# Attention's value products of two steps placed side by side, with a fourth probability buffer

## The chip, the cores and the metric

The kernel runs on the 8 cores of one Trainium2 chip, one launch for all of them. Each core computes 512 of the 4,096 rows of the result. The metric is the device time in microseconds (us) of the slowest core, as a median of several runs. A profile of one execution shows what each engine did: TensorE (PE; its weight loads are PEld), VectorE (DVE), ScalarE (ACT), GpSimd (POOL), and the DMA queues.

## The reference

Two sequences of 2,048 rows of 256 numbers go through attention, a mixture of experts, a gated product and the mixture of experts again, each behind a layer norm and added to its input. The change is in the attention:

```python
qkv = sn_dense(batch, W_qkv, u_qkv, sigma_qkv)          # weights scaled by an estimated norm
q, k, v = jnp.split(qkv, 3, axis=-1)                    # 16 heads of 16
att = jnp.einsum('bhqd,bhkd->bhqk', q, k) * scale
att = jnp.where(causal[None, None] == 0, big_neg, att)
att = jax.nn.softmax(att, axis=-1)
x = jnp.einsum('bhqk,bhkd->bhqd', att, v)
...
x = x + attention(layernorm(x)); x = x + ffn(layernorm(x))
x = x + gated(layernorm(x));     x = x + ffn(layernorm(x))
```

## The kernel before

Four cores share a sequence; a core's 512 queries are every fourth row, so that all cores have the same causal work. The keys are cut into 16 blocks of 128 rows (j = 0 to 15). Heads are taken in four groups of four (g = 0 to 3). One **step** k of the attention loop is one key block of one group: `STEPS` lists 16 steps for each of the first three groups (steps 0 to 47) and, for the last group, 8 steps for its first 256 queries (48 to 55) and 16 for the other 256 (56 to 71). Since early queries don't see late keys, the columns of a step shrink by 32 with each j: 512 at j = 0, 32 at j = 15 (256 at most in the last group).

A step consists of these parts:

- `scores(k, r)` on TensorE, r = 0, 1: keys by queries of two heads into PSUM tile ps2. In the first eight steps of a group each r has its own two banks and waits (`s_ex2`) for the exponential of the step before that read them. From j = 8 on, and in the last group, a step is "joined": both r go to ps2[j % 2], and wait for the exponentials two steps back.
- the exponentials on ScalarE (L868, one for each r; L863, one for a joined step): `pr[k % PRING]` <- exp(ps2). They wait for the scores (`s_s2`) and, through `s_pv`, for the value product that read this buffer `PRING` steps ago.
- the mask of the diagonal on GpSimd (L704), on pr.
- `values(k)` on TensorE (L1119, in the last group L1122): probabilities by values, four heads in four strips of 32 columns of the array, accumulated in PSUM over the steps of a group. On the chip each of the four fp32 matmuls is two passes, so that the trace has eight loads and eight matmuls for a step. It waits for the mask (`s_msk`) or the exponentials. At the end of a group VectorE copies the sums (L1436), and the first `values` of the next group waits for that.

The softmax needs the largest score of each query before its exponentials. For this a second stream runs in the same loop, one group ahead: `max_item(i)` multiplies queries by 512 keys (L1076) into a ring of three PSUM banks, and VectorE takes the maximum of each (L1417; with the causal mask L1414). `SLOTS[k]` says which items are in step k: 4, 4, 4, 3, 3, 4, 2, 3, 2, 3, 2, 1, 2, 1, 1, 2 for the 16 steps of groups 0 and 1; in group 2 they end with step 41. One item of a group is the "turn": TensorE turns the maxima round, ScalarE copies them (L842) and issues a DMA (L844) that puts them into the queries as an extra row, for which the next group's first scores wait.

TensorE's order is written out by hand: scores of step k with up to two items between and behind the two r, the value product of step k - `LAG` (`LAG` is 2), and the rest of the items. In a few steps ScalarE and GpSimd also split the expert weights of the later stage (L758 and L637, `PREP`), and TensorE projects finished groups (`project_out`, L957 to L959). Behind the loop come the experts, which TensorE does in three matmuls for each product (high and low parts).

Of the kernel before, what the change touches and what calls it, by code (L numbers as in the profile page):

```python
# [6 lines left out]
P = 128  # L7
B, N, D = 2, 2048, 256
# [5 lines left out]
CH = 512  # L14
# [10 lines left out]
BPART = 32  # L25
# [11 lines left out]
HPG = 4  # L37
# [58 lines left out]

QB = QN // KT
LAG = 2
PRING = 3
MINW = 256  # L100
HALF = QN // 2
HT = QT // 2
# [51 lines left out]
def step_cols(k):  # L154
    _, j, lo, hi = STEPS[k]
    w0 = max(QB * j, lo)
    return w0, min(w0, hi - MINW // 2)


def joined(k):  # L160
    return step_cols(k)[0] >= STEPS[k][3] - MINW


def masked(k):

    _, j, lo, hi = STEPS[k]
    return lo <= QB * j < hi


def masks_through(k):  # L170
    return sum(masked(i) for i in range(k + 1))
# [54 lines left out]
def build(nc, xk_in, xq_in, krow_in, live_in, wqkv_in, uqkv_in, sqkv_in, wproj_in, uproj_in, sproj_in,  # L226
          wffn_in, wd_in, b13_in, b2_in, gb_in, bd_in, out):
    f32, f32r, bf16 = mybir.dt.float32, mybir.dt.float32r, mybir.dt.bfloat16
# [9 lines left out]
    with ctx:  # L238
        def sb(name, shape, dt=f32, stack=ctx):
            return stack.enter_context(nc.sbuf_tensor(name, shape, dt))  # L240
# [17 lines left out]
        gb = sb("gb", [P, HT, EXP])  # L258
        rev = sb("rev", [P, HT, EXP])
        gate = [sb(f"gate{i}", [P, HT, 3 * BPART]) for i in range(2)]  # L260
        b2_raw = sb("b2_raw", [3 * BPART, D])
        b2 = sb("b2", [3 * BPART, D], f32r)
        lg = sb("lg", [P, HT, EXP])
        lgt = sb("lgt", [EXP, HALF])
# [29 lines left out]
        def two(stack, name, raw_shape, dt_raw=f32, dt=f32r):  # L294
# [3 lines left out]
            at.close()  # L298
            return raw, stack.enter_context(nc.sbuf_tensor(f"{name}_lo", raw_shape, dt))

        sil = [sb(f"sil{i}", [P, KC, HALF]) for i in range(2)]
        hf = [sb(f"hf{i}", [P, KC, HALF]) for i in range(2)]
        wd_hi = sb("wd_hi", [P, KC, GW], f32r)
# [64 lines left out]

        pro = ExitStack()
        xt = [[sb(f"xt{i}{h}", [P, KC, CH], f32r, pro) for h in range(2)] for i in range(XTR)]
        copies = ExitStack()
# [7 lines left out]
        wp_raw = sb("wp_raw", [P, NG, D], f32, pro)  # L381
        pro.close()
        prob = ExitStack()
        pr = [sb(f"pr{i}", [P, HPG, CH], f32, prob) for i in range(PRING)]
        prob.close()
        for e in (7, 8, 0, 1):
            expert_weights(e, ctx)
# [224 lines left out]
        def _(pool):  # L612
# [86 lines left out]
            for k in range(NSTEP):  # L699
                j = STEPS[k][1]  # L700
                if masked(k):
                    pool.wait_ge(s_ex2, 2 * k + 2)
                    block_ = pr[k % PRING][:, :, QB * j:QB * j + QB]
                    pool.affine_select(out=block_, in_=block_, compare_op=ALU.is_ge, fill=0.0, base=SEEN,  # L704
# [35 lines left out]
        def _(act):  # L740
# [113 lines left out]
            act.wait_ge(s_sig, 16)  # L854
            for k in range(NSTEP):
                g, j, _, end = STEPS[k]
                w0, _ = step_cols(k)
                if k >= PRING:
                    act.wait_ge(s_pv, k - PRING + 1)
                if joined(k):  # L860
                    act.wait_ge(s_s2, 2 * k + 2)
                    both = ps2[j % 2][:, :, :].rearrange("p r (s c) -> p (r s) c", c=MINW)
                    act.activation(pr[k % PRING][:, :, w0:end], both[:, :, w0 - end + MINW:MINW],  # L863
                                   ACT.Exp, scale=exp_scale[:, 0:1]).then_inc(s_ex2, 2)
                else:
                    for r in range(2):
                        act.wait_ge(s_s2, 2 * k + r + 1)
                        act.activation(pr[k % PRING][:, 2 * r:2 * r + 2, w0:CH], ps2[r][:, :, w0:CH],  # L868
                                       ACT.Exp, scale=exp_scale[:, 0:1]).then_inc(s_ex2, 1)
# [84 lines left out]
        def _(pe):  # L954
# [124 lines left out]
            def scores(k, r):  # L1079
                g, j, _, end = STEPS[k]  # L1080
                _, c0 = step_cols(k)
                if j == 0 and r == 0:
                    pe.wait_ge(s_m[g], 16)

                if joined(k):
                    if r == 0:
                        pe.wait_ge(s_ex2, 2 * (k - 1) + (not joined(k - 1)))
                elif j > 0:
                    pe.wait_ge(s_ex2, 2 * (k - 1) + r + 1)
                elif k > 0:  # L1090
                    pe.wait_ge(s_ex2, 2 * (k - 1 + r))
                keys_ = kp[0:ROWS, HPG // 2 * g + r, j * P:(j + 1) * P]
                if joined(k):

                    to = ps2[j % 2][:, r, :].rearrange("p (s c) -> p s c", c=MINW)[:, :, c0 - end + MINW:MINW]
                    mm = pe.matmul(to, keys_, qp[g % RING][0:ROWS, r:HPG:2, c0:end], start=True, stop=True)  # L1096
                else:
                    for s in range(2):
                        mm = pe.matmul(ps2[r][:, s, c0:CH], keys_, qp[g % RING][0:ROWS, query_place(2 * r + s), c0:CH],  # L1099
                                       start=True, stop=True)  # L1100
                if not joined(k):
                    mm.then_inc(s_s2, 1)
                elif r == 1:
                    mm.then_inc(s_s2, 2)

            def values(k):
                g, j, lo, end = STEPS[k]
                w0, _ = step_cols(k)
                if masked(k):
                    pe.wait_ge(s_msk, masks_through(k))  # L1110
                else:
                    pe.wait_ge(s_ex2, 2 * k + 2)
                if j == 0 and g > 0 and k != LAST0:
                    pe.wait_ge(s_oc, g)
                for h in range(HPG):
                    lhs = vt[:, j, VW * (HPG * g + h):VW * (HPG * g + h) + 32]
                    rows = slice(32 * h, 32 * h + 32)
                    if g < NG - 1:
                        mm = pe.matmul(po[rows, w0:CH], lhs, pr[k % PRING][:, h, w0:CH], start=(j == 0), stop=(j == KT - 1))  # L1119
                    else:  # L1120
                        to = po_b if lo == 0 else po
                        mm = pe.matmul(to[rows, w0 - lo:HALF], lhs, pr[k % PRING][:, h, w0:end],  # L1122
                                       start=(j == 0), stop=(end == QB * (j + 1)))
                mm.then_inc(s_pv, 1)
# [47 lines left out]
            for k in range(NSTEP + LAG):  # L1172
                items = SLOTS[k] if k < NSTEP else []

                early = [i for i in items if STREAM[i] != (NG - 1, "turn")][:2]
                if k < NSTEP:
                    scores(k, 0)
                    for i in early[:1]:
                        max_item(i)
                    scores(k, 1)  # L1180
                    for i in early[1:]:
                        max_item(i)
                if k in HALF_OUT_AT:
                    if HALF_OUT_AT[k] == 0:

                        pe.wait_ge(s_mts, NG)
                    project_out(0, [HALF_OUT_AT[k]])
                if k == LN0_TR:
                    transposes(NSEQ)
                if k >= LAG:  # L1190
                    values(k - LAG)
                for i in items[len(early):]:
                    max_item(i)
# [572 lines left out]
```

## Time and profile before

| | us |
|---|---|
| median of 3 runs | 401.81 (401.77 to 402.06) |
| the profiled execution | 400.7 |
| its span on the slowest core (core 7) | 399.0 |
| spans of the 8 cores | 397.1 to 399.0 |
| TensorE, matmuls busy | 369.4 (93%) |
| VectorE / ScalarE / GpSimd busy | 269.2 / 223.3 / 152.0 |
| attention loop, first scores to last value product | from about 82.6 to 204.5 |

The profiled time holds the span and some 1.7 us around it. Times within the span count from the first instruction. Busy shares are means over stages with different limits, so a stage is read by itself. Matmuls overlap: what one adds to the time is the distance from its start to the next one's start, not its duration. In a row of the timeline, instructions of one line that follow each other are merged ("x8"), with the time from the first one's start to the last one's end.

### The profile page before, as it was taken

What the parts mean: (1) busy time and instruction counts of PE and PEld (TensorE: products, weight loads), DVE (VectorE), ACT (ScalarE), POOL (GpSimd) and SP (SyncE); (2) the same over time, 40 slices, a digit from 0 to 9 for tenths busy, and PEclk for the clock granted to TensorE, in tenths of its full rate; (3) what the DMA queues carried; (4) which work ended last, traced back from release to release, by engine and by line L of the source; (5) the groups of instructions that cost most, each with busy time, mean ns of one, the idle gap of its engine ahead of it and who ended that gap; (6) DMA issues with size and microseconds to landing.
All of it is one profiled execution on the core that took longest, in us unless ns stands there. A gap on an engine that the chain in (4) does not pass through costs nothing.

```text
span 399.0 us, 7494 instructions; the slowest of 8 cores (397.1 to 399.0 us)
## 1 busy us (share of the span) xinstructions
PE 369.4 (93%) x2778; PEld 300.1 (75%) x2778; DVE 269.2 (67%) x659; ACT 223.3 (56%) x391; POOL 152.0 (38%) x219
## 2 busy tenths in 40 slices
PE   0569899999999999999999999999999999999996
PEld 0357777765464555554479999999999999999996
DVE  2366756798988989927336787586956769475443
ACT  1747545257767777768866763635345463553331
POOL 6547034054523553462157492031332314323231
PEclk9989999779999999999999999999999999999999
DMA  7856648369812002012036000000000000000000
GB/s 164 200 183 197 226 139 180 71 161 230 164 40 81 1 3 81 2 51 110 0 95 240 0 2 2 0 2 2 1 2 2 0 2 1 2 2 26 2 2 26
DMA packets 14203, 26.89 MB, mean 67 GB/s; under 512 B 3293, under 2 KB 7752, under 8 KB 13768
## 3 DMA queue, kind: packets, MB, share of 16 engines
q1 hardware_dynamic: 13558, 26.24, 23.9%
q8 instruction: 22, 0.36, 0.4%
q10 hardware_dynamic: 610, 0.18, 0.3%
q14 instruction: 13, 0.11, 0.1%
HBM read 19.01 MB, written 5.78 MB: 62 GB/s over the span
## 4 chain that ended last, share of the span: by engine, by line
PE 71%; DVE 13%; ACT 6%; DMA 4%; issue 3%; SPq 1%; POOL 0%; ACTq 0%; DVEq 0%
PE ps L957 8%; PE ps L958 8%; PE ps L959 8%; PE bank L1076 8%; PE bank L1119 6%; PE bank L957 5%; PE ps L1096 5%; PE bank L959 5%; PE bank L958 5%; DMA xs<-xk_in 4%; PE ps L1099 4%; DVE part L1417 3%; PE bank L1122 2%; DVE hf L1663 1%; ACT pr L863 1%
## 5 line engine op out<-in xcount | busy, mean ns | idle before, releaser
L957 PE MATMUL ps<-xtf,whi 128*128 128x256 f32 x320 | 91.2, 285 | 1.4 <-DVE hf L1663 1.4
L958 PE MATMUL ps<-xtf,whi 128*128 128x256 f32 x320 | 90.5, 283 | 0.0
L959 PE MATMUL ps<-xtf,w_lo 128*128 128x256 f32 x320 | 90.5, 283 | 0.0
L737 POOL TENSOR_TENSOR hh<-hf,hh 128x512 fp32r<-128x512 f32 x30 | 39.4, 1313 | 105.7 <-ACT hh L933 105.7
L1076 PE MATMUL bank<-kp,qp 97*128 97x512 f32 x144 | 59.9, 450 | 3.2 <-DVE part L1417 1.8
L957 PEld LDWEIGHTS ps<-xtf,whi 128*128 128x128 f32 x320 | 61.2, 191 | 2.1 <-POOL w_lo L637 1.0
L933 ACT ACTIVATE hh<-hf 128x512 fp32r<-128x512 f32 x40 | 25.3, 632 | 66.7 <-DVE hf L1663 66.6
L958 PEld LDWEIGHTS ps<-xtf,whi 128*128 128x128 f32 x320 | 61.2, 191 | 0.0
L959 PEld LDWEIGHTS ps<-xtf,w_lo 128*128 128x128 f32 x320 | 61.2, 191 | 0.0
L1417 DVE TENSOR_REDUCE part<-bank 128x1 f32<-128x512 f32 x84 | 53.4, 684 | 6.7 <-PE bank L1076 6.5
L1663 DVE SCALAR_TENSOR_TENSOR hf<-ps,b,sil 128x256 f32<-128x256 f32 x80 | 34.9, 478 | 33.7 <-PE ps L959 20.6
L868 ACT ACTIVATE pr<-ps,exp_scale 128x1024 f32<-128x1024 f32 (+7 forms) x48 | 42.0, 925 | 16.5 <-PE ps L1099 16.4
L637 POOL TENSOR_TENSOR w_lo<-w_raw,whi 128x256 fp32r<-128x256 f32 x60 | 45.0, 772 | 5.4 <-ACT whi L758 5.2
L863 ACT ACTIVATE pr<-ps,exp_scale 128x1024 f32<-128x1024 f32 (+7 forms) x48 | 38.0, 802 | 14.9 <-PE ps L1096 14.1
L957 PE MATMUL bank<-whi,hh 128*128 128x256 f32 x160 | 45.9, 287 | 0.0
L1076 PEld LDWEIGHTS bank<-kp,qp 97*128 97x128 f32 x144 | 27.6, 200 | 23.7 <-DVE part L1417 13.8
L958 PE MATMUL bank<-w_lo,hh 128*128 128x256 f32 x160 | 45.3, 283 | 0.0
L959 PE MATMUL bank<-whi,hh 128*128 128x256 f32 x160 | 45.2, 283 | 0.0
L1583 DVE SCALAR_TENSOR_TENSOR x<-bank,gate,x 128x256 f32<-128x256 f32 x80 | 34.8, 476 | 14.8 <-PE bank L959 14.8
L704 POOL TENSOR_SCALAR_AFFINE_SELECT pr<-pr 128x128 f32<-128x128 f32 x64 | 20.9, 330 | 62.3 <-ACT pr L868 38.3
L1414 DVE CUSTOM_DVE_ANT_0 bank<-bank,mask_max 128x512 f32<-128x512 f32 x60 | 40.4, 712 | 4.4 <-PE bank L1076 4.2
L923 ACT ACTIVATE sil<-ps,b 128x256 f32<-128x256 f32 x80 | 33.3, 468 | 17.0 <-PE ps L959 16.9
(222 smaller groups left out, 696.8 us busy)
## 6 DMA issues: line engine op xcount, KB each, us to landing
w_raw<-wffn_in SPq DMA_DIRECT2D x10, 768.0 KB, 8.4
k_split<-kst SPq DMA_DIRECT2D x8, 512.0 KB, 3.6
kp<-k_split SPq DMA_DIRECT2D x6, 512.0 KB, 15.1
xs<-xk_in SPq DMA_DIRECT2D x4, 512.0 KB, 13.9
qp<-q_split SPq DMA_DIRECT2D x24, 64.0 KB, 3.9
kp<-kst SPq DMA_DIRECT2D x24, 64.0 KB, 2.1
kp<-k_split SPq DMA_DIRECT2D x3, 384.0 KB, 7.3
q_split<-kst SPq DMA_DIRECT2D x2, 512.0 KB, 3.2
```

The lines of the kernel that those rows point to most:

```text
L637: pool.tensor_tensor(piece_of(wlo, wd_lo, piece), piece_of(wraw, wd_raw, piece), piece_of(whi, wd_hi, piece).bitcast(f32), ALU.subtract).t ...
L737: pool.tensor_tensor(hh[u % HRING][1][:, :, :], hf[u % 2][:, :, :], hh[u % HRING][0][:, :, :].bitcast(f32), ALU.subtract).then_inc(s_hlo, 1)
L863: act.activation(pr[k % PRING][:, :, w0:end], both[:, :, w0 - end + MINW:MINW], ACT.Exp, scale=exp_scale[:, 0:1]).then_inc(s_ex2, 2)
L868: act.activation(pr[k % PRING][:, 2 * r:2 * r + 2, w0:CH], ps2[r][:, :, w0:CH], ACT.Exp, scale=exp_scale[:, 0:1]).then_inc(s_ex2, 1)
L957: pe.matmul(out_ap, lh, rh, start=start, stop=False)
L958: pe.matmul(out_ap, lh, rl, start=False, stop=False)
L959: return pe.matmul(out_ap, ll, rh, start=False, stop=stop)
L1076: pe.matmul(psum[:, :], qp[g % RING][0:MROW, query_place(h), s * P:(s + 1) * P], kp[0:MROW, (HPG * g + h) // 2, c * CH:(c + 1) * CH], star ...
L1414: dve.tensor_tensor_reduce(out=ring[i % RING][:, :], in0=ring[i % RING][:, :], in1=mask_max[:, :], scale=1.0, scalar=-3e38, op0=ALU.add, o ...
L1417: dve.tensor_reduce(part[g % 2][:, h, s, c:c + 1], ring[i % RING][:, :], AX.X, ALU.max).then_inc(s_mx, 1)
L1583: i = dve.scalar_tensor_tensor(xs_, py[u % 2][:, t * D:(t + 1) * D], gate[ph % 2][:, t, e:e + 1], xs_, ALU.mult, ALU.add)
L1663: i = dve.scalar_tensor_tensor(hf[u % 2][:, k, :], ps2[u % 2][:, 1, k * HALF:(k + 1) * HALF], b13[:, 1, KC * e + k:KC * e + k + 1], sil[u ...
```

## The change

TensorE's loop does no value product in even steps and two in odd ones from step 3 on: those of steps k - 3 and k - 2. The probabilities of a step are so needed for up to one step longer, and `PRING` goes from 3 to 4. The fourth buffer is a new tile, `pr_last`. SBUF space for it comes from the expert biases' raw tile `b2_raw`, which now lies over the tiles of the experts' stage (`sil`).

```diff
 LAG = 2
-PRING = 3
+PRING = 4
...
-        b2_raw = sb("b2_raw", [3 * BPART, D])
...
+        biases = ExitStack()
+        b2_raw = sb("b2_raw", [3 * BPART, D], f32, biases)
+        biases.close()
...
+        pr_last = sb("pr_last", [P, HPG, CH])
...
-        pr = [sb(f"pr{i}", [P, HPG, CH], f32, prob) for i in range(PRING)]
+        pr = [sb(f"pr{i}", [P, HPG, CH], f32, prob) for i in range(PRING - 1)] + [pr_last]
...
-                if k >= LAG:
+                if k > LAG and k % 2:
+                    values(k - LAG - 1)
                     values(k - LAG)
```

TensorE's order before, in steps 38 and 39 (the same in steps 6, 7 and 22, 23 with other tiles; L1099 are scores, L1076 items of the maxima, L1119 value products; x3 are the other three heads):

```order
L1099 MATMUL ps2_0<-qp2,kp 128x320 [waits s_ex2]
L1099 MATMUL ps2_0<-qp2,kp 128x320
L1076 MATMUL bank6<-kp,qp0 128x512 [waits s_mx]
L1099 MATMUL ps2_1<-qp2,kp 128x320 [waits s_ex2]
L1099 MATMUL ps2_1<-qp2,kp 128x320
L1076 MATMUL bank7<-kp,qp0 128x512 [waits s_mx]
L1119 MATMUL bank4<-pr0,vt 32x384 [waits s_msk]
L1119 MATMUL bank4<-pr0,vt 32x384 x3
L1099 MATMUL ps2_0<-qp2,kp 128x288 [waits s_ex2]
L1099 MATMUL ps2_0<-qp2,kp 128x288
L1076 MATMUL bank5<-kp,qp0 128x512 [waits s_mx]
L1099 MATMUL ps2_1<-qp2,kp 128x288 [waits s_ex2]
```

And in the changed kernel, from the same place (lines lie four further on: L1103 are the scores, L1080 the items, L1123 the value products):

```order
L1103 MATMUL ps2_0<-qp2,kp 128x320 [waits s_ex2]
L1103 MATMUL ps2_0<-qp2,kp 128x320
L1080 MATMUL bank6<-kp,qp0 128x512 [waits s_mx]
L1103 MATMUL ps2_1<-qp2,kp 128x320 [waits s_ex2]
L1103 MATMUL ps2_1<-qp2,kp 128x320
L1080 MATMUL bank7<-kp,qp0 128x512 [waits s_mx]
L1103 MATMUL ps2_0<-qp2,kp 128x288 [waits s_ex2]
L1103 MATMUL ps2_0<-qp2,kp 128x288
L1080 MATMUL bank5<-kp,qp0 128x512 [waits s_mx]
L1103 MATMUL ps2_1<-qp2,kp 128x288 [waits s_ex2]
L1103 MATMUL ps2_1<-qp2,kp 128x288
L1080 MATMUL bank6<-kp,qp0 128x512 [waits s_mx]
```

The product of step 36 (384 columns), which stood between the scores of steps 38 and 39, is gone from there; it comes behind these rows, next to that of step 37.

In the last group there are no items of the maxima. TensorE's order before, around steps 62 to 64 (L1096 are joined scores, L1122 value products):

```order
L1122 MATMUL bank4<-pr1,vt 32x256 [waits s_ex2]
L1122 MATMUL bank4<-pr1,vt 32x256 x3
L1096 MATMUL ps2_0<-qp0,kp 128x512 [waits s_ex2]
L1096 MATMUL ps2_0<-qp0,kp 128x512
L1122 MATMUL bank4<-pr2,vt 32x256 [waits s_ex2]
L1122 MATMUL bank4<-pr2,vt 32x256 x3
L1096 MATMUL ps2_1<-qp0,kp 128x2x224 [waits s_ex2]
L1096 MATMUL ps2_1<-qp0,kp 128x2x224
```

And in the changed kernel (L1100 and L1126):

```order
L1126 MATMUL bank4<-pr0,vt 32x256 [waits s_ex2]
L1126 MATMUL bank4<-pr0,vt 32x256 x3
L1126 MATMUL bank4<-pr1,vt 32x256 [waits s_ex2]
L1126 MATMUL bank4<-pr1,vt 32x256 x3
L1100 MATMUL ps2_0<-qp0,kp 128x512 [waits s_ex2]
L1100 MATMUL ps2_0<-qp0,kp 128x512
L1100 MATMUL ps2_1<-qp0,kp 128x2x224 [waits s_ex2]
L1100 MATMUL ps2_1<-qp0,kp 128x2x224
```

Two products stand together and, behind them, the scores of two steps. The other engines' instructions and DMAs keep their order; at the loop's start one exponential loses its wait for a buffer.

## Rows read from the trace of the kernel before

**Rows 1.** Busy time by stretch (PE, PEld, DVE, ACT, POOL; clock; DMA share; GB/s).

```profile
120.26:151.62 31.36, 30.93 (x217) 17.18 (x217) 27.73 (x64) 23.48 (x37) 13.84 (x27) 1.00 0.08 27
...
176.48:204.60 28.12, 27.36 (x280) 14.31 (x280) 12.47 (x21) 22.54 (x30) 7.10 (x21) 1.00 0.16 58
204.60:399.00 194.40, 189.18 (x1556) 186.15 (x1556) 128.16 (x321) 92.68 (x189) 69.89 (x71) 1.00 0.07 21
```

**Rows 2.** Timeline, TensorE, steps 34 and 35 (start, duration, engine, line, tiles, shape).

```profile
152.05 0.16 PEld L1119 LDWEIGHTS bank<-pr,vt 128*32 128x32 f32 x8 [0.25 <-issue]
152.05 1.07 PE L1119 MATMUL bank<-pr,vt 128*32 128x512 f32 x8
...
153.05 0.73 PE L1076 MATMUL bank<-kp,qp 97*128 97x512 f32 x2
...
153.62 0.55 PE L1099 MATMUL ps<-qp,kp 98*128 98x416 f32 x2
...
154.00 0.39 PE L1076 MATMUL bank<-kp,qp 97*128 97x512 f32 x1
...
154.24 0.54 PE L1099 MATMUL ps<-qp,kp 98*128 98x416 f32 x2
...
154.61 0.39 PE L1076 MATMUL bank<-kp,qp 97*128 97x512 f32 x1
...
154.93 1.01 PE L1119 MATMUL bank<-pr,vt 128*32 128x480 f32 x8
```

**Rows 3.** Timeline, TensorE, the value product of 32 columns and what follows.

```profile
178.65 0.27 PE L1119 MATMUL bank<-pr,vt 128*32 128x32 f32 x8
178.85 0.62 PE L1096 MATMUL ps<-qp,kp 98*128 98x384 f32 x2
```

**Rows 4.** Timeline, TensorE and ScalarE, step 22 and the first scores of 23.

```profile
129.97 0.46 PE L1099 MATMUL ps<-qp,kp 98*128 98x320 f32 x2
130.26 0.40 PE L1076 MATMUL bank<-kp,qp 97*128 97x512 f32 x1
...
130.52 1.48 ACT L868 ACTIVATE pr<-ps,exp_scale 128x640 f32<-128x640 f32 x2 [0.67 <-PE ps L1099]
...
131.89 0.42 ACT L758 ACTIVATE whi<-w_raw 128x256 fp32r<-128x256 f32 x1
...
131.97 0.53 PE L1099 MATMUL ps<-qp,kp 98*128 98x288 f32 x2
```

**Rows 5.** Timeline, VectorE, between the second and third group.

```profile
146.50 3.87 DVE L1417 TENSOR_REDUCE part<-bank 128x1 f32<-128x512 f32 x6 [0.25 <-PE bank L1076]
```

**Rows 6.** Timeline, ScalarE, after the second group's turn.

```profile
142.85 0.42 ACT L877 ACTIVATE b<-b_raw 96x256 fp32r<-96x256 f32 x1 [0.60 <-ACT mneg_t L842]
143.17 0.62 ACT L881 ACTIVATE ah<-rdb 128x512 fp32r<-128x512 f32 x1
143.69 0.92 ACT L863 ACTIVATE pr<-ps,exp_scale 128x384 f32<-128x384 f32 x2
```

**Rows 7.** Timeline, GpSimd and TensorE, end of the third group.

```profile
170.93 1.14 POOL L704 TENSOR_SCALAR_AFFINE_SELECT pr<-pr 128x128 f32<-128x128 f32 x1 [0.50 <-ACT pr L863]
172.03 1.27 POOL L713 TENSOR_TENSOR rdb<-osb,rdb 128x512 f32<-128x512 f32 x1
...
173.62 0.48 PE L1119 MATMUL bank<-pr,vt 128*32 128x160 f32 x8 [0.52 <-POOL pr L704]
```

**Rows 8.** Timeline, TensorE and ScalarE, wide steps of the last group's second half.

```profile
194.79 0.64 PE L1122 MATMUL bank<-pr,vt 128*32 128x256 f32 x8
...
194.98 4.42 ACT L863 ACTIVATE pr<-ps,exp_scale 128x1024 f32<-128x1024 f32 x4 [0.82 <-PE ps L1096]
...
196.02 0.64 PE L1122 MATMUL bank<-pr,vt 128*32 128x256 f32 x8
```

**Rows 9.** Timeline, ScalarE and TensorE, between the last group's halves.

```profile
186.62 3.13 ACT L863 ACTIVATE pr<-ps,exp_scale 128x1024 f32<-128x1024 f32 x3
...
187.78 0.73 PE L1096 MATMUL ps<-qp,kp 98*128 98x512 f32 x2 [0.22 <-ACT pr L863]
```

**Rows 10.** Waits of TensorE's matmuls from 88 to 206 (total, times, longest).

```profile
PE ps L1096 <- ACT pr L863: 0.6, 3, 0.2
```

## The prediction

> **What bounds the kernel now.** I looked first at the table by stretches [rows 1]. The attention loop's second group of four heads takes 31.36 us with TensorE busy 30.93, VectorE 27.73 and ScalarE 23.48. The last group, done in two halves (176.48 to 204.60), takes 28.12 us with TensorE at 27.36, ScalarE at 22.54 and VectorE at 12.47. So TensorE is the first limit in both; behind it stands VectorE in the first three groups and ScalarE in the last. The distance to that second limit caps any gain: at most 3.6 us in a group, 5.6 us in the last one. After 204.60 TensorE is busy 189.18 of 194.40 us on work that the change doesn't touch. Its first matmuls wait for the loop's last sums and its late weight loads and splits are issued behind the loop's last steps, so I let what the loop gains or loses reach the end one for one. The granted clock is 1.00 in all three rows.
>
> Then I read TensorE in order of time [rows 2]. A maximum's matmul among its like takes 0.24 us to the next start (154.00 to 154.24). The one ahead of a value product takes 0.32 (154.61 to 154.93), and the two maxima behind one take 0.57 (153.05 to 153.62) instead of 0.48. The value product of step 32, 512 columns, holds TensorE for 1.00 us (152.05 to 153.05); that of step 47, 32 columns, for 0.20 [rows 3]. A line through these two is 0.053 us per 32 columns and a rest of 0.15 us that doesn't depend on the columns. **A visit to the value products thus has a fixed price**: 0.08 on entry, 0.15 inside and 0.09 on leaving, 0.32 to 0.33 us.
>
> **What the change removes.** Two value products that stand together pay this price once. There are 72 steps, so 36 pairs, and 36 x 0.33 = 11.9 us of TensorE's time goes if the second product streams on behind the first. No trace of before has two steps' products in a row. The nearest row is inside one product: every product is two passes over the columns, and the eight weight loads of both passes lie within 0.16 us while the matmuls go on for 1.07 [rows 2]. The upper bound is 0.33 saved, the lower one zero. I take 0.33, since the second product uses the same four column strips as the pass before it.
>
> The Trainium skill says in "TensorE: Matmul & The Clock Gate", Part 3 (What overlaps and what doesn't), that a weight load overlaps a running matmul only when it aims at other rows of the array. All eight loads here aim at the same 128 rows, and the trace shows the last four beside the first pass. By that rule the second product's loads would stand in the open; the trace speaks against it.
>
> **What the change moves.** It adds no instruction. An even step has no value product any more, and an odd step has two. The fourth probability buffer keeps ScalarE from waiting: exponentials of step k need the value product of step k - 4 to be done, which stands ahead of the scores of step k in TensorE's own order; so the buffer's wait costs nothing. The moved bias tile lies where only the later stage writes, long after its last reader: zero. VectorE, ScalarE, GpSimd and the DMA queues keep their order. What is lost is **cover**. Before, the value product stood between the scores of step k and those of k+1, which need the exponentials of step k to free their PSUM banks. I walked through the steps with the durations of the trace, stretch by stretch.
>
> *Steps 0 to 7 of a group.* Each pair of heads' scores waits for its own exponential of the step before. Step 22: scores at 129.97, first exponential 0.55 later, the two take 1.48 us [rows 4], so the banks come back about 1.4 and 2.1 us after 129.97 (0.55, then half or all of 1.48, and about 0.1 for the overlap of two exponentials and the release). Before, the next scores stood 2.00 us later (131.97), with the product in between. Without it TensorE has only two score groups (0.29 each, 129.97 to 130.26) and two maxima, 2 x 0.29 + 2 x 0.24 = 1.06 us, so it waits 0.34, and 0.19 more at the second pair of heads, which is 0.53 against 0.33 saved: minus 0.15 to 0.20. Steps 20/21, with three and four maxima, cover more: about 0.39 waited, minus 0.06. At steps 2/3 VectorE is behind already, and three PSUM banks hold at most 1.8 us of maxima (0.6 each [rows 5]) while two wide products take 1.8 us plus entry and exit; VectorE runs dry, minus 0.2 in the first group. ScalarE's weight copies, 0.42 us [rows 4], come behind the even step's exponentials and fall under the pair of products. Sum over three groups: 3 x (-0.06 - 0.15) - 0.2 = -0.8.
>
> *Steps 8 to 11.* Here scores alternate between two banks and need exponentials two steps back, which the pair of products covers. In the pair of steps 8/9 the walk meets no wait, so the whole 0.33 stays, in three groups +1.0. In that of 10/11 VectorE's maxima are as dense as TensorE's work (banks come free 0.2 us late), +0.2, in two groups +0.4.
>
> *The change of groups.* VectorE sets the pace: six maxima in a row from 146.50 [rows 5]. Around 142 to 145 ScalarE's queue (the transposed maxima with their DMA issue, a bias copy, the scaled outputs) delays the exponential of step 29 to 143.69 [rows 6]. Step 28's product lay under that wait; paired with step 29's it comes after it, -0.2, and the walk through steps 30 to 35 gives +0.15. In the first change ScalarE has no such queue, +0.35. Together +0.3.
>
> *The end of the third group.* The product of step 43 waits for GpSimd, whose mask of step 42 takes 1.14 and the product behind it 1.27 us [rows 7]. That chain begins with the exponential of step 42 and keeps its time; behind it three visits less bring +0.55.
>
> *The last group.* In the wide steps of the second half the period is 1.23 us (products 194.79 and 196.02) and ScalarE's exponentials come 1.1 us apart or less [rows 8]; with pairs TensorE wants 2 x 1.23 - 0.33 = 2.13 for two steps, and ScalarE, at 1.04 an exponential when it is full [rows 9], stretches every other pair to 2.3. Steps 60 to 65, three pairs at 0.33: +1.0. Steps 66/67 wait for the exponential of step 65 about as long as they save: 0. Steps 68 to 71: +0.7, one visit less and the scores of step 71 ahead of two more products. First half: the pair of steps 50/51 waits 0.4 for the exponential of step 49, 52 to 55 save 0.3 twice, +0.5. Steps 56 to 59: ScalarE is full (three exponentials 186.62 to 189.75, [rows 9]) and TensorE waited for it; the product of step 56 that stood before the scores of step 59 now comes after, -0.3. Together +1.9.
>
> Sum: -0.8 + 1.4 + 0.3 + 0.55 + 1.9 = 3.3 us gained of the profiled 400.7, so 397.4; the median shown is 401.81, 1.1 us above that execution, and the same 3.3 us from it make **398.5 us**. Of 11.9 us saved on TensorE, some 8.6 are lost again to waits for ScalarE, VectorE and GpSimd.
>
> **Rivals.**
>
> *More of the saving stays.* If the waits in steps 0 to 7 come out half as long, as ScalarE gets its scores earlier than my walk says, 12 pairs give back 0.25 each, 3 us: 395.5. For it speaks that VectorE and ScalarE have 3.6 to 5.6 us of room in each stretch [rows 1]; against it, that the exponential chain is a plain sum of rows.
>
> *Slower.* Place: from an even step to the odd one behind it, steps 2 to 7 and 18 to 23 and 34 to 39. Mechanism: ScalarE's weight copy (0.42) stands ahead of the odd step's exponentials. In my walk the pair of products hides these. Where the second products wait for the masks behind them, or the next even step for the banks, each of 9 pairs and the three changes of groups pays the copy of 0.42, 12 x 0.42 = 5.0 us: 398.5 + 5.0 = 403.5. It decides from the point at which ScalarE's work for two steps (at steps 20/21 four exponentials of about 0.85, an estimate between the 0.74 of 640 columns [rows 4] and the 1.04 of 1024 [rows 9], and two copies: 4.2 us) exceeds TensorE's pair (4.9 us in the walk): 0.7 us of room. For it speaks that VectorE's dry spells add to the same pairs; against it, this room.
>
> *The saving isn't there.* If the second product pays half the fixed price (its weight loads, 0.16, in the open), 36 pairs save 0.17 less. Where TensorE is the limit, some 20 of the 36, that is 3.3 us: no change, 401.8. The skill's rule above is this case; the trace's loads speak against it.
>
> **How the numbers follow.** The forecast has a chance of 0.53, with 397.0 to 400.9 as its own range (its end terms by a third either way, and the price saved between half and whole); more of the saving has 0.12; no change 0.13; slower 0.22. A measurement of this kernel can tell about 0.2% (0.8 us) from no change. So faster 0.65, within 0.2% 0.13, slower 0.22. The range reaches from the first rival to near the second, 395.5 to 403.0, and leaves out about 0.2.
>
> **What would show it.** Right: a second product starts within 0.45 us of the first's second pass, and the entry and exit gaps appear 36 times instead of 72; TensorE waits for ScalarE's exponentials (lines of the exponentials as releasers of scores) at odd steps up to 7 of each group, 0.3 to 0.5 us per pair, where before its scores waited 0.6 us in the whole loop [rows 10]; VectorE shows longer single idle stretches, 0.6 to 0.8 us; the last group shrinks from 28.1 us to about 26.2, the first three by about 1.5 together. Wrong: the loop's first three groups longer than before by more than 1 us; weight loads of the second product that start only after the first has drained; a time behind 204.60 that doesn't move along with the loop's end.

## The result, and the profile after

The changed kernel takes 404.51 us where the kernel before, run beside it, takes 402.06 (medians of 17 runs each): a ratio of 1.0054, 95% interval 1.0038 to 1.0070. It is slower by 2.4 us, 0.5%. The forecast was 398.5, and the range ended at 403.0. One run in each 17 lay in a slower state, and the ratio leaves it out. The profiled execution took 405.14 us; its spans are 399.2 to 403.3, core 7 the slowest again.

The first view is the table by stretches of core 7, cut at the last value products of the second and third group, and from the loop's end on (PE, PEld, DVE, ACT, POOL; clock; DMA share; GB/s).

```profile
121.42:153.73 32.31, 30.90 (x219) 17.58 (x218) 27.31 (x64) 23.03 (x37) 13.87 (x27) 1.00 0.09 26
153.73:184.53 30.80, 29.05 (x212) 17.29 (x212) 19.99 (x46) 20.33 (x33) 13.86 (x26) 0.94 0.20 65
...
208.84:403.30 194.46, 189.26 (x1556) 186.24 (x1556) 128.15 (x321) 92.65 (x189) 69.92 (x71) 1.00 0.06 21
```

Against [rows 1] the second group is 0.95 longer (32.31 for 31.36) although TensorE has eight visits less in it. The stretch behind the loop is as long as before (194.46 for 194.40), so what the loop loses reaches the end one for one. And the third group has a mean clock of 0.94: TensorE ran for a while at its lower level, 1.2 GHz in place of 2.4. In the kernel before the clock stays at 1.00 from the loop's first value products to its end.

**The saving is there.** TensorE's timeline of core 7, steps 19 and 21, two pairs of value products:

```profile
126.19 1.87 PE L1123 MATMUL bank<-pr,vt 128*32 128x512 f32 x16
127.99 0.50 PE L1080 MATMUL bank<-kp,qp 97*128 97x512 f32 x1
...
131.44 0.96 PE L1123 MATMUL bank<-pr,vt 128*32 128x448 f32 x8
132.21 0.88 PE L1123 MATMUL bank<-pr_last,vt 128*32 128x416 f32 x8
133.02 0.73 PE L1080 MATMUL bank<-kp,qp 97*128 97x512 f32 x2
```

The second product starts 0.77 us behind the first (131.44 to 132.21). At 0.053 us per 32 columns the first one's 448 columns are worth 0.74; of the fixed 0.33 only 0.03 is paid again. It is 0.03 in 34 of the 36 pairs of core 1, whose clock holds; the pair of steps 42 and 43 waits for GpSimd's mask, and the last pair has 0.21.

**VectorE runs dry behind it.** VectorE's timeline of core 7 in the same group (the bracket is the idle time and what ended it):

```profile
126.21 1.29 DVE L1422 TENSOR_REDUCE part<-bank 128x1 f32<-128x512 f32 x2
128.53 3.71 DVE L1422 TENSOR_REDUCE part<-bank 128x1 f32<-128x512 f32 x6 [1.03 <-PE bank L1080]
133.56 0.70 DVE L1419 CUSTOM_DVE_ANT_0 bank<-bank,mask_max 128x512 f32<-128x512 f32 x1 [1.32 <-PE bank L1080]
...
138.28 1.29 DVE L1422 TENSOR_REDUCE part<-bank 128x1 f32<-128x512 f32 x2 [0.77 <-PE bank L1080]
```

While 1.8 us of products run TensorE makes no maxima, and VectorE eats up the three banks and stands still for 1.03, 1.32 and 0.77 us. In the kernel before, VectorE's waits for the maxima in the second group were these (total, times, longest):

```profile
DVE part L1417 <- PE bank L1076: 1.5, 4, 0.6
...
DVE bank L1414 <- PE bank L1076: 1.0, 2, 0.5
```

and in the changed kernel these:

```profile
DVE part L1422 <- PE bank L1080: 2.3, 3, 1.0
DVE bank L1419 <- PE bank L1080: 1.7, 2, 1.3
```

2.5 us have become 4.0, in five longer stops instead of six.

**TensorE's clock falls in the loop, at two places.** The first is the end of the third group. TensorE, GpSimd and VectorE of core 2:

```profile
176.64 0.48 PE L1123 MATMUL bank<-pr_last,vt 128*32 128x160 f32 x8 [1.18 <-POOL pr_last L708]
...
178.11 0.41 PE L961 MATMUL bank<-wph,ah 128*128 128x256 f32 x1
178.32 0.41 PE L962 MATMUL bank<-wpl,ah 128*128 128x256 f32 x1
```

```profile
173.83 0.31 POOL L708 TENSOR_SCALAR_AFFINE_SELECT pr<-pr 128x128 f32<-128x128 f32 x1 [0.65 <-ACT pr L867]
174.10 2.22 POOL L717 TENSOR_TENSOR rdb<-osb,rdb 128x512 f32<-128x512 f32 x1
176.28 0.31 POOL L708 TENSOR_SCALAR_AFFINE_SELECT pr_last<-pr_last 128x128 f32<-128x128 f32 x1
```

```profile
173.84 1.36 DVE L1506 SCALAR_TENSOR_TENSOR wpl<-wp_raw,scl,wph 128x1024 fp32r<-128x1024 f32 x1
```

GpSimd's product took 1.27 us before [rows 7]. Now it starts 0.26 us behind a VectorE product of 1.36 (the low part of the output weights) and takes 2.22. The mask that stands behind it comes late, and TensorE stands still for 1.18 us before the value product that waits for the mask. In the kernel before, the same VectorE product ran beside the mask of step 42 (the one of 1.14 in [rows 7]) and was over before GpSimd's product began:

```profile
170.62 1.27 DVE L1501 SCALAR_TENSOR_TENSOR wpl<-wp_raw,scl,wph 128x1024 fp32r<-128x1024 f32 x1
```

The table by stretches of the changed kernel, core 2:

```profile
175.00:177.20 2.20, 1.02 (x17) 0.39 (x18) 0.20 (x1) 1.20 (x4) 1.85 (x3) 1.00 0.02 4
177.20:180.60 3.40, 3.40 (x27) 2.81 (x28) 0.00 (x0) 1.10 (x3) 2.07 (x4) 0.50 0.09 11
```

TensorE is busy 1.02 of 2.20 us, and from 177.2 to 180.6 its clock stands at 0.50: a matmul of 256 columns takes 0.21 us to the next start (178.11 to 178.32), where at full clock it takes 0.12 (the last rows of e10 below). Four of the eight cores (2, 5, 6, 7) show this; their third group takes 30.7 to 30.9 us, that of the others 29.4. The others have the same idle stretch and no fall.

The second place is the change between the last group's halves. TensorE of core 0, and its stretches:

```profile
185.25 0.24 PE L1126 MATMUL bank<-pr_last,vt 128*32 128x32 f32 x8
186.00 0.73 PE L1100 MATMUL ps<-qp,kp 98*128 98x512 f32 x2 [0.51 <-ACT pr L867]
187.53 0.86 PE L1100 MATMUL ps<-qp,kp 98*128 98x512 f32 x2 [0.79 <-ACT pr L867]
188.19 0.41 PE L961 MATMUL bank<-wph,ah 128*128 128x256 f32 x1
```

```profile
185.00:188.00 3.00, 1.70 (x21) 0.99 (x21) 1.50 (x2) 3.00 (x4) 0.00 (x0) 1.00 0.00 0
188.00:191.40 3.40, 3.40 (x24) 1.87 (x22) 2.15 (x5) 2.02 (x3) 0.00 (x0) 0.50 0.02 5
```

Scores of two wide steps stand side by side here, with no value product between them (e4 below has one there), and each waits for ScalarE, which is busy for all of the first three us. Five cores (0, 3, 4, 5, 6) fall, and their second half takes 19.2 us; that of the others takes 17.7. Only core 1 has neither fall. From the first matmul of the maxima, at 64.7, to the last value product it takes 140.8 us, as long as the cores of the kernel before whose clock comes back as early at the loop's start (140.6 to 140.9).

### The profile page after: what moved, and what is told of

It reads as the page before. It is cut to its first block, busy times and chain, and to the rows that moved or that the text cites. A ratio compares the mean times of both kernels' runs of the same rounds, so it can differ in the third digit from the quotient of the medians.

```text
span 403.3 us, 7493 instructions; the slowest of 8 cores (399.2 to 403.3 us)
## 1 busy us (share of the span) xinstructions
PE 369.9 (92%) x2778; PEld 306.1 (76%) x2778; DVE 268.2 (67%) x659; ACT 221.0 (55%) x391; POOL 151.9 (38%) x219
## 4 chain that ended last, share of the span: by engine, by line
PE 68%; DVE 14%; ACT 7%; DMA 5%; issue 4%; SPq 1%; POOL 1%; ACTq 0%; DVEq 0%
PE ps L961 8%; PE ps L962 8%; PE ps L963 8%; PE bank L1080 7%; PE bank L1123 5%; PE bank L961 5%; PE bank L963 5%; PE bank L962 5%; DMA xs<-xk_in 5%; PE ps L1103 4%; PE ps L1100 4%; DVE part L1422 3%; ACT pr L867 2%; PE bank L1126 2%; DVE hf L1668 1%
## 5 line engine op out<-in xcount | busy, mean ns | idle before, releaser
L1080 PE MATMUL bank<-kp,qp 97*128 97x512 f32 x144 | 60.5, 459 | 3.7 <-DVE part L1419 1.9
L1080 PEld LDWEIGHTS bank<-kp,qp 97*128 97x128 f32 x144 | 28.3, 203 | 23.9 <-DVE part L1422 11.2
L872 ACT ACTIVATE pr<-ps,exp_scale 128x1024 f32<-128x1024 f32 (+5 forms) x36 | 32.4, 953 | 17.6 <-PE ps L1103 17.5
L867 ACT ACTIVATE pr<-ps,exp_scale 128x1024 f32<-128x1024 f32 (+5 forms) x36 | 29.6, 844 | 15.0 <-PE ps L1100 14.3
L708 POOL TENSOR_SCALAR_AFFINE_SELECT pr<-pr 128x128 f32<-128x128 f32 x48 | 14.9, 310 | 56.8 <-ACT pr L872 34.1
```

What stands on the lines that cost most here:

```text
L1080: pe.matmul(psum[:, :], qp[g % RING][0:MROW, query_place(h), s * P:(s + 1) * P], kp[0:MROW, (HPG * g + h) // 2, c * CH:(c + 1) * CH], star ...
```

## The experiments

The theory (A in the expectations): outside the two places the pairs cost what VectorE's dry spells take and win where it isn't needed; the two idle stretches drop the clock, and each fall costs 1.5 us. Rivals: the fourth buffer and the moved bias tile cost something; ScalarE or TensorE itself, not VectorE, eats the saving; the clock falls for the loop as a whole and not at places.

All kernels stand in one table. A stage is the distance between the last value products of two groups, worked out core by core; where cores fall in two sets, both are given. The first group isn't shown: at its start the clock is still at the lower level, on some cores for 3.4 us longer, and on these the group takes 1.2 us more in both kernels; like for like the pairs cost 0.3 there.

| kernel | ratio to before (95%) | group 2 | group 3 | first half | second half |
|---|---|---|---|---|---|
| before | 1 | 31.37 | 29.28 | 7.16 | 18.46 |
| after | 1.0054 (1.0038 to 1.0070) | 32.31 | 29.38; 30.7 to 30.9 on 4 cores | 6.61 | 17.69; 19.2 on 5 |
| e1, buffer alone | 0.9997 (0.9983 to 1.0011) | 31.39 | 29.33 | 7.16 | 18.46 |
| e2, pairs of steps 0 to 39 | 1.0055 (1.0035 to 1.0075) | 32.32 | 29.82 | 7.16 | 18.46 |
| e3, all but four pairs | 1.0033 (1.0013 to 1.0053) | 32.32 | 29.48; 32.1 to 32.3 on 2 | 6.94 | 16.93 |
| e4, last group alone | 0.9968 (0.9952 to 0.9984) | 31.39 | 29.32 | 7.06 | 16.94 |
| e5, after, one wait more | 1.0014 (0.9999 to 1.0030) | 32.31 | 28.97 | 6.61 | 17.69; 19.2 on 5 |
| e6, singles, half scan | one time, 396.09 us | 30.81 | 28.37 | 7.16 | 18.46 |
| e7, pairs, half scan | one time, 397.50 us | 30.94 | 27.97; 29.44 on 1 | 6.60 | 17.70; 19.2 on 7 |
| e8, chosen pairs and the wait | 0.9948 (0.9924 to 0.9972) | 31.25 | 28.76 | 7.06 | 16.93 |
| e9, both places mended | 0.9984 (0.9967 to 1.0001) | 32.32 | 28.98; 30.45 on 2 | 6.94 | 16.93 |
| e10, the pairs 54 and 56 alone | 1.0044 (1.0027 to 1.0060) | 31.38 | 29.33 | 6.82 | 19.23; 20.76 on 3 |

**e1: the fourth buffer and the moved bias tile, no pairs.** The same edit, with another list `PAIRED` (the even steps whose product is put off to stand with the next one), makes e2 to e4, e6 and e8 to e10.

```diff
+PAIRED = ()
+VALUES_AT = [[i for i in range(NSTEP) if k == i + LAG + (i in PAIRED)] for k in range(NSTEP + LAG)]
...
-                if k > LAG and k % 2:
-                    values(k - LAG - 1)
-                    values(k - LAG)
+                for i in VALUES_AT[k]:
+                    values(i)
```

> The four probability buffers and the moved bias tile, with every value product in its old place. Theory A (the loss comes from the pairs' order: VectorE runs dry at the changes of groups, and TensorE idles long enough at two places for its clock to fall): the same as before, 402.0 us within 0.2%, second group 31.3 to 31.4 us from its first group's last value product to its own. Rival (the new place of the tiles costs something, in bank or port conflicts): about 404, the same extra 0.9 us in the second group.

401.87 us against 402.07, and every stage as before within 0.05. The buffer and the tile cost nothing; the loss lies in the order of the products.

**e2: pairs in the first groups, of steps 0 to 39.**

```diff
+PAIRED = range(0, 40, 2)
```

> Pairs only in steps 0 to 39, single value products from step 40 on, so that both places where the clock fell are as before. Theory A: the second group takes 32.3 us as in the changed kernel, the first 0.3 to 0.6 more than before, the rest as before: +1.3 to 1.6 us, 403.4, and no fall of the clock after 95 us on any core. Rival (the clock alone makes the loss): the same as before, 402.0.

404.61 us, 1.2 more than expected. The second group is 32.32, as in the changed kernel, and the clock doesn't fall from there to the loop's end: this loss of 0.95 has nothing to do with the clock. The third group loses 0.54, which the expectation didn't have. The stages' losses (0.3, 0.95, 0.54) add up to 1.8, and the mean span of all cores and runs is 1.7 longer than that of the kernel before (400.2 and 398.5). The median is 2.5 longer; what makes the rest on the slowest core isn't shown. In the profiled execution that core is one whose clock came back up late at the loop's start, 1.2 us. GpSimd's product at the third group's end takes 2.22 us here too, and TensorE waits 0.98 for the mask behind it on every core, and none falls.

**e3: all pairs but those of steps 42, 44, 54 and 56**, the ones at the two places.

```diff
+PAIRED = [i for i in range(0, NSTEP, 2) if i not in (42, 44, 54, 56)]
```

> All pairs but those of steps 42 to 45 and 54 to 57, which stand singly as before. Theory A: no clock falls at 175 to 182 or 187 to 193 us; like the one core of the changed kernel whose clock stayed up, whose loop took as long as before: 402.0 (401.4 to 402.6). Rival (the clock plays no part, VectorE makes all of the loss): 404 to 404.5, as the changed kernel.

402.95 us, 0.95 more than expected. The second half takes 16.93 on all cores, 1.53 less than before, with no fall: taking those two pairs apart mends that place. At the third group's end the expectation missed. Cores 2 and 5 fall there all the same, for 6.8 us. TensorE's timeline of core 2 shows why:

```profile
175.26 0.48 PE L1126 MATMUL bank<-pr_last,vt 128*32 128x160 f32 x8 [1.32 <-POOL pr_last L711]
```

The product of step 43 stands by itself again and waits even longer, 1.32 us, since GpSimd's product (L717 above, here L720) still takes 2.22 beside VectorE's. Taking apart the pair at that place doesn't take away the wait.

**e4: pairs in the last group alone.**

```diff
+PAIRED = [i for i in range(LAST0, NSTEP, 2) if i not in (54, 56)]
```

> Pairs only in the last group (steps 48 to 71, but not 54 to 57), where there are no maxima for VectorE. Theory A: the first half gains about 0.5 us and the second 0.6 to 0.8 as on the changed kernel's cores with the full clock: 400.8 (faster by 0.2 to 0.35%). Rival (a pair saves nothing that lasts anywhere, as ScalarE takes it back): 402.0.

The time is as expected: 400.62 against 402.07, with no fall. Where VectorE has no maxima to take, the pairs win 1.6 us in the loop. The split isn't as expected: 0.10 in the first half in place of 0.5, and 1.52 in the second in place of 0.6 to 0.8. TensorE of core 0 between the halves, with the product of step 54 back between the wide scores:

```profile
185.14 0.73 PE L1103 MATMUL ps<-qp,kp 98*128 98x512 f32 x2 [0.17 <-ACT pr L870]
185.81 0.64 PE L1129 MATMUL bank<-pr,vt 128*32 128x256 f32 x8
186.67 0.73 PE L1103 MATMUL ps<-qp,kp 98*128 98x512 f32 x2 [0.22 <-ACT pr L870]
```

The waits are 0.17 and 0.22 where the changed kernel had 0.51 and 0.79.

**e5: the changed kernel, VectorE's weights product behind GpSimd's.** One line in VectorE's program makes it wait for GpSimd's L717, so that the two don't run beside each other.

```diff
                 if k == OUT_LOW_AT:
                     dve.wait_ge(s_wph, 1)
+                    dve.wait_ge(s_am, 2)
```

> The changed kernel with one wait more on VectorE: the low part of the output weights (1.27 us, step 44) starts only when GpSimd's scaled outputs of group 1 (1.27 us alone, 2.22 us beside VectorE's work) are done. TensorE's single wait for GpSimd's mask of step 43, 1.2 us, should shrink to about 0.3. Theory A (that one long idle stretch lets TensorE's clock fall): no fall between 175 and 184 us on any core, third group 28.5 to 29.4 us on all eight instead of 29.4 or 30.8; the falls at 188 to 194 stay. Time 403.5 (402.8 to 404.2). Rival (the clock falls for the loop's lower TensorE work as a whole): the falls stay on about half of the cores, 404.5.

402.60 against 401.83, better than expected by 0.9. GpSimd, VectorE and TensorE of core 2:

```profile
172.25 1.27 POOL L717 TENSOR_TENSOR rdb<-osb,rdb 128x512 f32<-128x512 f32 x1
173.48 0.31 POOL L708 TENSOR_SCALAR_AFFINE_SELECT pr_last<-pr_last 128x128 f32<-128x128 f32 x1
173.74 1.35 POOL L708 TENSOR_SCALAR_AFFINE_SELECT pr<-pr 128x128 f32<-128x128 f32 x1
```

```profile
173.64 1.28 DVE L1507 SCALAR_TENSOR_TENSOR wpl<-wp_raw,scl,wph 128x1024 fp32r<-128x1024 f32 x1 [1.57 <-POOL rdb L717]
```

```profile
173.84 0.48 PE L1123 MATMUL bank<-pr_last,vt 128*32 128x160 f32 x8 [0.24 <-POOL pr_last L708]
...
175.25 0.51 PE L1100 MATMUL ps<-qp,kp 98*128 98x256 f32 x2 [0.50 <-ACT pr L867]
```

GpSimd's product is back at 1.27, on all eight cores, the wait of 1.18 has become 0.24, and no core falls there: the third group takes 28.97, less than in the kernel before. Now the next mask runs beside VectorE's product (it starts 0.10 behind it) and takes 1.35 instead of 0.31.

The Trainium skill says in "SBUF — State Buffer", section "Who interferes with whom", that a VectorE instruction with two inputs in SBUF contends with a GpSimd instruction that reads SBUF, and that the second to start is blocked until the first is done. The trace agrees: the mask loses 1.04 us of the 1.18 that VectorE's product still ran, and in the changed kernel GpSimd's product loses 0.95 of 1.10 (VectorE's ran until 175.20).

**e6 and e7: VectorE scans half of each maximum's columns (256 of 512)**, in e6 with single products and in e7 with pairs; the maxima of the other half are left out (in the masked maxima, another line, too). This takes VectorE's pace out of the group and leaves the rest.

```diff
-                    dve.tensor_reduce(part[g % 2][:, h, s, c:c + 1], ring[i % RING][:, :], AX.X, ALU.max).then_inc(s_mx, 1)
+                    dve.tensor_reduce(part[g % 2][:, h, s, c:c + 1], ring[i % RING][:, 0:256], AX.X, ALU.max).then_inc(s_mx, 1)
```

> Single value products with four buffers, and VectorE scans only half of the columns (256 of 512) of each bank of maxima, so that it has slack; the maxima that enter the softmax are those of half the keys. Only the second group's length counts, beside the next kernel: I expect 28.5 to 30.5 us instead of 31.4.

> The changed kernel (pairs) with the same half scan on VectorE. Theory A (VectorE, run dry and then the bound, makes the pairs' loss of 0.95 us in the second group): that group is shorter than with single products and half scans, by 0.3 to 1.5 us. Rival (ScalarE's exponentials without cover make the loss): still longer, by 0.3 to 0.9 us.

With full scans pairs cost 0.94 in the second group; with half scans 0.13 (30.94 for 30.81). So VectorE makes 0.8 of the 0.94. But no expectation was met: e6's group is longer than expected, and without VectorE's limit the pairs still win nothing, where eight visits less, at 0.30, should have brought 2.4 us. The waits of TensorE's weight loads from 120 to 156, a group and a part of the next, point to what takes that. (A load can wait while matmuls still run, so not all of this is time lost.) In e6:

```profile
PEld ps L1106 <- ACT pr L875: 0.8, 2, 0.6
```

and in e7:

```profile
PEld ps L1103 <- ACT pr L872: 3.5, 9, 0.5
```

These are scores that wait for the exponentials of the step before, 3.5 us in nine waits instead of 0.8 in two (2.7 in seven, in the second group alone): the cover that the walk spoke of. The kernels with full scans show the same. The weight loads of the second group that wait for ScalarE, before:

```profile
PEld ps L1099 <- ACT pr L868: 0.8, 2, 0.6
...
PEld ps L1096 <- ACT pr L863: 0.5, 1, 0.5
```

and in the changed kernel:

```profile
PEld ps L1103 <- ACT pr L872: 1.8, 5, 0.4
PEld ps L1100 <- ACT pr L867: 1.2, 1, 1.2
```

1.3 us have become 3.0. So ScalarE is a second limit: by e7 it takes about what the visits should have won, and VectorE makes the loss beyond that. That it is ScalarE is read from these waits; no run takes its part out.

**e8: the version from these findings.** The pairs that win (one in each of the first three groups, and the last group's without those at the change of halves), with the wait of e5.

```diff
+PAIRED = [8, 24, 40] + [i for i in range(LAST0, NSTEP, 2) if i not in (54, 56)]
...
+                    dve.wait_ge(s_am, 2)
```

> Pairs only where the traces showed a gain: steps 8/9 of the first three groups and the last group without 54 to 57, with the wait of e5 on VectorE. Theory A: the last group gains 1.5 us as in e4, each pair of steps 8/9 0.25, the wait some tenths: 399.8 (399.0 to 400.6), no fall of the clock. Rival (the gains of steps 8/9 are given back at VectorE's next stretch): 400.6 as e4.

400.12 against 401.83, ratio 0.9948: it beats the kernel before by 0.5% (0.24 to 0.76%), and by the two ratios the changed kernel by about 1%. All stages of the table are shorter than before, and no core falls.

**e9: all pairs but 54 and 56, with the wait of e5.**

```diff
+PAIRED = [i for i in range(0, NSTEP, 2) if i not in (54, 56)]
...
+                    dve.wait_ge(s_am, 2)
```

> The changed kernel with both places mended at once: VectorE's low weights product waits for GpSimd's product at the end of the third group, and the pairs of steps 54 and 56 are taken apart. All other pairs stay. Theory A (two idle stretches of TensorE drop the clock; what they cost is what the trace shows at these places, and no more): no granted clock below full after 95 us on any core; second group 32.3, third 29.0, first half 6.9 to 7.1, second half 16.9. Against the kernel before that is +0.25 and +0.94 in the first two groups, -0.3, -0.2 and -1.5 behind them: the loop 0.8 shorter, 401.2 (400.7 to 401.7) where the kernel before takes 402.0, a ratio of 0.998. Rival (the clock falls because this loop as a whole is less busy, not because of two places): a fall turns up at another step on some cores, a stage there is 1.5 longer, and the time is 402.4 to 403.

401.10 against 401.72, about the number expected, and by its interval not to be told from no change. Between the changed kernel's ratio and this one's lie 0.0070, 2.8 us: 0.8 of them are the stages of cores without a fall (0.40 in the third group, 0.43 in the two halves), and the other 2.0 are put down to falls that are gone. But two cores (3 and 7) still fall at the third group's end, which the theory excluded and none did in e5 with the same code up to there. TensorE of core 3:

```profile
173.33 0.48 PE L1126 MATMUL bank<-pr_last,vt 128*32 128x160 f32 x8 [0.23 <-POOL pr_last L711]
...
174.74 0.67 PE L1103 MATMUL ps<-qp,kp 98*128 98x256 f32 x2 [0.51 <-ACT pr L870]
175.21 0.42 PE L964 MATMUL bank<-wph,ah 128*128 128x256 f32 x1
```

Waits of 0.23 and 0.51, and the clock is down from 174.9 on. Over the traces of all kernels in the table, 7 of 32 cores fall at this place where the wait for the mask is 0.75 or longer (the changed kernel, e2, e3, e7), and 2 of 64 where it is shorter. So a shorter wait makes falls rarer and doesn't exclude them.

**e10: the two pairs at the change of halves alone.**

```diff
+PAIRED = (54, 56)
```

> Only the pairs of steps 54 with 55 and 56 with 57, at the change between the last group's halves; all other products one by one as before, with the fourth buffer. Theory A (this one place makes TensorE idle long enough, whatever came before): groups 2 and 3 as before, 31.4 and 29.3; first half 6.7 to 6.9; second half 19.2 on cores whose clock holds (the pair's loss of 0.75, as it stands between 16.93 and 17.69 in the runs so far) and 20.7 on cores where it falls at 186 to 193, which are some of the eight; time 402.5 to 403.7 where the kernel before takes 402.0. Rival (TensorE gets into the idle stretch only because the pairs ahead of it bring it there early): no fall on any core, second half 18.5 to 19.2, time 401.8 to 402.4.

As the theory said: 403.40 against 401.72, slower by 0.44%, from two pairs out of 36. The second half loses 0.77 on every core, and another 1.5 on the three that fall. TensorE of core 4, which falls, and of core 0, which doesn't:

```profile
183.66 0.73 PE L1103 MATMUL ps<-qp,kp 98*128 98x512 f32 x2 [0.51 <-ACT pr L870]
185.19 0.99 PE L1103 MATMUL ps<-qp,kp 98*128 98x512 f32 x2 [0.79 <-ACT pr L870]
185.98 0.41 PE L964 MATMUL bank<-wph,ah 128*128 128x256 f32 x1
```

```profile
186.29 0.73 PE L1103 MATMUL ps<-qp,kp 98*128 98x512 f32 x2 [0.51 <-ACT pr L870]
187.81 0.73 PE L1103 MATMUL ps<-qp,kp 98*128 98x512 f32 x2 [0.79 <-ACT pr L870]
188.38 0.28 PE L964 MATMUL bank<-wph,ah 128*128 128x256 f32 x1
188.50 0.28 PE L965 MATMUL bank<-wpl,ah 128*128 128x256 f32 x1
```

The waits are the same to the hundredth. Why one core's clock falls and the other's holds, no run here tells. But the place is clear: in the kernels with these two pairs (the changed one, e5, e7, e10) every core has the waits of 0.51 and 0.79, and 20 of 32 fall; in the other eight they are 0.17 and 0.22, and none of 64 falls.

## Why the prediction was wrong

By its own steps, gains in us (the prediction's terms put together by group; measured on cores whose clock holds):

| | predicted | measured |
|---|---|---|
| first group: steps 0 to 7 -0.4, 8 to 11 +0.5, change +0.35 | +0.5 | -0.3 |
| second group: -0.2, +0.5, -0.05 | +0.3 | -0.94 |
| third group: -0.2, +0.3, end +0.55 | +0.7 | -0.1 |
| last group | +1.9 | +1.3 |
| sum | +3.3 | 0.0 |
| falls of the clock, on the slowest core | none | -2.4 |

Two things failed above all: the walk through the first three groups, where +1.5 was predicted and -1.3 measured, and the clock, which was taken as given.

**The price of a visit: right.** A product behind another pays 0.03 of the 0.33 again. The rule on weight loads that the prediction quoted from the Trainium skill ("TensorE: Matmul & The Clock Gate", Part 3) would have the second product's loads in the open. The trace doesn't agree: by the prediction's estimate they would cost 0.16 there, and it shows 0.03. The rival that paid this price again is out.

**Buffer, tile and the stretch behind the loop: right.** e1 gives zero, and the stretch behind the loop takes 194.4 to 194.9 us in all kernels.

**Steps 0 to 11: the losses too small, the gains too large; here lies the largest part of the walk's miss.** Counted by TensorE's own steps, from one pair of value products to the next, the second group lost 0.30, 0.16 and 0.27 in steps 18 to 23 and won 0.26 in steps 24 and 25; the walk had 0, -0.06, -0.15 and +0.33. Steps 26 and 27 lost 0.14 where +0.2 stood. The term counted VectorE's dry spell behind wide pairs once, 0.2 in the first group alone. The trace has one of 1.0 in each of the three groups, and in the first two one of 1.32 behind the next pair. ScalarE's waits, which the walk had, were there too, 3.0 us of TensorE's weight loads in the second group.

**The change of groups: wrong in sign.** It gave -0.05 in the second group and +0.35 in the first. Measured were -0.3 for the second change, and the first group as a whole came out 0.8 below its terms. In the second change the wait that the walk had named is there, and larger than its 0.2. TensorE's scores stand still for the exponential of step 29, behind ScalarE's queue, for 0.91 us where it was 0.2 before:

```profile
148.06 0.38 PE L1100 MATMUL ps<-qp,kp 98*128 98x256 f32 x1 [0.91 <-ACT pr L867]
```

The prediction had also named VectorE as the pace there and then let TensorE's savings through. The 3.6 us between VectorE's 27.73 and the 31.36 [rows 1] were read as room; 2.5 of them are waits for maxima that TensorE had not made yet (above). For the first change no run parts the two.

**The third group's end: its size without the fall about right, by luck; its cover not.** From the product of step 39 to that of step 47 (TensorE's steps 42 to 49) the changed kernel wins 0.52 on core 1, whose clock holds, for 0.55 predicted. But the unforeseen wait is in that: without it, in e5, the group is 0.41 shorter still. And "that chain begins with the exponential of step 42 and keeps its time" was false. GpSimd's 1.14 and 1.27 [rows 7] were taken as fixed; they depend on which of GpSimd's instructions runs beside VectorE's weights product. The moved products shifted that partner from the mask to the product: 2.22 us, and a wait of 1.18.

**The last group: right in the wide steps, too small a loss at the change of halves.** Without the pairs 54 and 56 it wins 1.6 to 1.75 (e4, e3). These two lose 0.76 in the second half and win 0.33 in the first; the walk had -0.3 there for steps 56 to 59.

**The clock: not in the prediction at all.** "The granted clock is 1.00 in all three rows" was taken as given. The walk itself had TensorE waiting longer in one piece, 0.4 to 0.5 us at a time, and asked only for the length of the wait, not for what a wait does to the clock. With 4 and 5 cores falling, seven of eight pay 1.5 us or twice that, and the slowest core sets the time. The 2.4 us between the stages' sum, zero, and the result are put down to these falls as what is left. The clocks of the runs without a trace bear it out. Over the 16 runs that the ratio counts, the granted clock of the slowest core is 0.969 on the mean, which is 25.0 us of its span at half clock; in the kernel before, run beside e9, it is 0.976, 19.1 us. The 5.9 us more, at 1.5 for 3.4, are worth 2.6. In e9 it is 0.975, 19.8 us. Which of the two places had how many of them, these clocks don't tell.

**The slower rival** gave 403.5, 1.0 below the result, by another cause. It had ScalarE's weight copy at nine pairs and three changes, 5.0 us. ScalarE's lateness is real, and with VectorE out of the way it takes about what the pairs should win. But of the loss of 0.94 in the second group VectorE makes 0.8 (e7 against e6), and the last group won. Whether the copy of 0.42 makes ScalarE late, no run shows. The prediction's own sign of being wrong, the first three groups more than 1 us longer, came: 1.3 on cores whose clock holds.

## What to carry to other kernels

Packing an engine's small visits together saves their fixed price only if the engines that it feeds can live through the longer gap: ask for each consumer how long its buffers last (three banks of 0.6 us against 1.8 us of products here), not how busy it is on the mean. Ask too which wait the moved work used to cover (here that for ScalarE's exponentials). Keep such packing mostly to stretches without that consumer, as e8 does. And look at the longest idle stretches of TensorE that a change makes, since one wait of about a microsecond can bring the clock down and cost more than all the packing saved.

## What was not expected of the hardware

- TensorE's clock went from 2.4 to 1.2 GHz for 3.4 us (6.8 in e3) after waits of 1.18, of 0.51 and 0.79, and on two cores of e9 of 0.23 and 0.51 us, in stages where TensorE is busy for 94% of the time (29.05 of 30.80). Each fall of 3.4 us cost 1.5. With the same waits to 0.01 us some cores fell and some didn't, and a wait of 0.98 (e2) made none of eight fall.
- GpSimd's product of 128x512 takes 1.27 us alone and 2.22 beside a VectorE product of two inputs; its mask of 128x128 takes 0.31 alone and 1.14 or 1.35 beside it.
